# Second expert layer of a language-model tower: the first product as five rounded passes, with changed routing, entry and norms

## The edit

In the second expert loop, the first product is no longer two fp32 products per half of the columns, but five fp32r products. The gathered row is widened so that its last 64 channels stand twice; ScalarE copies the turned rows rounded (`x_hi`), VectorE takes the remainders, and the weights are split into a rounded part and its remainder (`prepare_wide`) while the routing runs. The second layer's routing computes its logits with the router weights held and 512 tokens streaming, and turns the 8-row result; the counts within a token block are joined into one product per eight blocks; the numbered marks move from GpSimd to ScalarE. In the second attention, the entry's norm, scale, shift and residual become two VectorE operations per block of rows and one GpSimd addition of beta to the residual's other term; two barriers before the loop go; the first norm of both attentions moves from GpSimd to VectorE, and in the first attention the root and norm of all sequences are issued eight steps earlier. The diff, cut to its core:

```diff
-    first, last = -66, SEQ_STEPS * (BATCH - 1) + 82
+    first, last = -74, SEQ_STEPS * (BATCH - 1) + 82
...
+                def first_norm():
+                    dve.wait_ge(s["rstd_done"], 2)
+                    for t in range(T):
+                        for to, channels in ((0, slice(0, DIM)), (DIM, slice(CA, DIM))):
+                            width = channels.stop - channels.start
+                            nc.vector.tensor_scalar(xn[:, t, to:to + width], hid[:, t, channels],
+                                                    mv[:, t, 0:1], rstd[:, t:t + 1], ALU.subtract, ALU.mult
+                                                    ).then_inc(s["norm_done"], 1)
...
-                    if (q := seq_at(n, -66)) is not None:
+                    if (q := seq_at(n, -74)) is not None:
                         moments(q)
                     if n == first:
                         low_weights()
+                        first_norm()
                         prepare()
...
-                    if (q := seq_at(n, -66)) is not None:
-                        normalize(q)
+                    if (q := seq_at(n, -74)) is not None:
+                        root(q)
+                        if q:
+                            normalize(q)
...
-        nc.vector.tensor_copy(b_one[CB:P, :], const["bias_rows"][CB:P, 0:1].broadcast_to([CB, SEQ]))
-        nc.vector.memset(minus[:, :].bitcast(F32), 0.0)
-        nc.gpsimd.memset(shift[:, :, :].bitcast(F32), 0.0)
-        nc.all_engine_barrier()
-        for at in (0, HALF):
-            nc.vector.memset(minus[at:at + 1, :].bitcast(F32), -1.0)
-        nc.all_engine_barrier()
-
...
-                def entry_norm(q, ts):
-                    dve.wait_ge(s["rstd3_done"], 2 * q + 2)
+                def entry_centre(q, ts):
                     dve.wait_ge(s["moments3_done"], T * (q + 1))
                     for t in ts:
                         rows = hid[:, q * T + t, :]
-                        nc.vector.tensor_scalar(rows, rows, mv3[:, t, 0:1], rstd3[:, t:t + 1],
-                                                ALU.subtract, ALU.mult).then_inc(s["normed3"], 1)
-
-                def entry_scale(q):
-                    dve.wait_ge(s["normed3"], T * (q + 1))
-                    rows = hid[:, q * T:(q + 1) * T, :]
-                    nc.vector.tensor_tensor(rows, rows, w["gamma"][:, :].unsqueeze(1).broadcast_to([P, T, DIM]),
-                                            ALU.mult).then_inc(s["scaled3"], 1)
-
-                def entry_residual(q):
+                        nc.vector.scalar_tensor_tensor(rows, rows, mv3[:, t, 0:1], w["gamma"][:, :],
+                                                       ALU.subtract, ALU.mult).then_inc(s["centred3"], 1)
+
+                def entry_finish(q, ts):
+                    dve.wait_ge(s["rstd3_done"], 2 * q + 2)
                     dve.wait_ge(s["shifted3"], q + 1)
-                    dve.wait_ge(s["entered"], 16 * (q + 1))
-                    rows = hid[:, q * T:(q + 1) * T, :]
-                    nc.vector.tensor_tensor(rows, z[:, :, :], rows, ALU.add).then_inc(s["hid_done"], 1)
+                    dve.wait_ge(s["centred3"], T * q + ts.stop)
+                    for t in ts:
+                        rows = hid[:, q * T + t, :]
+                        nc.vector.scalar_tensor_tensor(rows, rows, rstd3[:, t:t + 1], z[:, t, :],
+                                                       ALU.mult, ALU.add).then_inc(s["hid_done"], 1)
...
+                    if n == -22:
+                        first_norm()
...
-                    pool.wait_ge(s["scaled3"], q + 1)
-                    rows = hid[:, q * T:(q + 1) * T, :]
-                    nc.gpsimd.tensor_tensor(rows, rows, w["beta"][:, :].unsqueeze(1).broadcast_to([P, T, DIM]),
-                                            ALU.add).then_inc(s["shifted3"], 1)
+                    pool.wait_ge(s["entered"], 16 * (q + 1))
+                    nc.gpsimd.tensor_tensor(z[:, :, :], z[:, :, :],
+                                            w["beta"][:, :].unsqueeze(1).broadcast_to([P, T, DIM]), ALU.add
+                                            ).then_inc(s["shifted3"], 1)
...
+                    if n == -25:
+                        root(0)
+                    if (q := seq_at(n, -22)) is not None and q:
                         root(q)
                     for half, shift_by in enumerate((-20, -16)):
-                        if (q := seq_at(n, shift_by)) is not None:
+                        if (q := seq_at(n, shift_by)) is not None and q:
                             normalize(q, range(2 * half, 2 * half + 2))
...
+                    sp.dma_start(src[q * SEQ:(q + 1) * SEQ, DIM:DIM + CB].rearrange("(t p) c -> p t c", p=P),
+                                 hid[:, q * T:(q + 1) * T, CA:DIM]).then_inc(rows_sent, 16)
...
-            @block.gpsimd
-            def _(pool):
-                for c in range(CHUNKS):
-                    g = c % ROUNDS
-                    pool.wait_ge(s["tile_found"], c + 1)
-                    if c >= 2:
-                        pool.wait_ge(s["numbered"], c - 1)
-                    nc.gpsimd.tensor_tensor(
-                        numbered_mark[:, c % 2, :, :], tile_mark[:, c % 2, :, :],
-                        const["token"][:, g * G:(g + 1) * G].unsqueeze(2).broadcast_to([P, G, COLS]),
-                        ALU.mult).then_inc(s["tile_marked"], 1)
...
+                    else:
+                        nc.scalar.copy(lT[:, q % 2, :], ps_g[0:E, :]).then_inc(s["gate_done"], 1)
...
+                if split is not None:
+                    split["scalar_end"](act)
+                for c in range(CHUNKS):
+                    g = c % ROUNDS
+                    act.wait_ge(s["tile_found"], c + 1)
+                    if c >= 2:
+                        act.wait_ge(s["numbered"], c - 1)
+                    for i in range(G):
+                        at = g * G + i
+                        ins = nc.scalar.activation(numbered_mark[:, c % 2, i, :], tile_mark[:, c % 2, i, :], ACT.Copy,
+                                                   scale=const["token"][:, at:at + 1])
+                    ins.then_inc(s["tile_marked"], 1)
...
-                    nc.tensor.matmul(ps_g[0:GATE_HID, :], w["gate_a"][:, :], xTa[:, q % 2, :], start=True, stop=False)
-                    nc.tensor.matmul(ps_g[0:GATE_HID, :], w["gate_b"][:, :], xTb[:, q % 2, :], start=False,
+                    rows = GATE_HID if first_layer else E
+                    wa, wb = (w["gate_a"], w["gate_b"]) if first_layer else (w["router_a"], w["router_b"])
+                    nc.tensor.matmul(ps_g[0:rows, :], wa[:, :], xTa[:, q % 2, :], start=True, stop=False)
+                    nc.tensor.matmul(ps_g[0:rows, :], wb[:, :], xTb[:, q % 2, :], start=False,
                                      stop=True).then_inc(s["gate_in_psum"], 1)
...
-                            nc.tensor.matmul(lg, xTa[:, q % 2, tok], w["router_a"][:, :], start=True, stop=False)
-                            ins = nc.tensor.matmul(lg, xTb[:, q % 2, tok], w["router_b"][:, :], start=False, stop=True)
+                            ins = nc.tensor.transpose(lg, lT[:, q % 2, tok], const["ident"][0:E, 0:E])
...
+                    own = slice(r * G, (r + 1) * G)
+                    nc.tensor.matmul(ps_c[:, own.start * E:own.stop * E], before[:, :],
+                                     both[:, own, :].rearrange("p t e -> p (t e)"), start=False, stop=False)
                     for t in range(r * G, (r + 1) * G):
-                        nc.tensor.matmul(ps_c[:, t * E:(t + 1) * E], before[:, :], both[:, t, :], start=False, stop=False)
...
+            xs = sb("xs", [P, 16 * P], F32R)
+            x_hi = xs[:, 0:4 * P].rearrange("p (i k q) -> p i k q", i=2, k=2)
+            x_lo, x_one = (xs[:, at * P:(at + 2) * P].rearrange("p (i q) -> p i q", i=2) for at in (4, 6))
...
+                        if not first_layer:
+                            dve.wait_ge(s["x_hi_done"], j + 1)
+                            nc.vector.tensor_tensor(x_lo[:, j % 2, :], xT_ps[:, 0:P], x_hi[:, j % 2, 0, :].bitcast(F32),
+                                                    ALU.subtract).then_inc(s["xTa_done"], 1)
+                            both = x_hi[CB:P, j % 2, 1, :]
+                            nc.vector.tensor_tensor(both, xT_ps[CB:P, P:2 * P], both.bitcast(F32),
+                                                    ALU.subtract).then_inc(s["xTb_done"], 1)
+                            nc.vector.tensor_copy(x_one[0:CB, j % 2, :], x_hi[0:CB, j % 2, 1, :].bitcast(F32)
+                                                  ).then_inc(s["x_one_done"], 1)
+                            return
...
+                    def high_x(j):
+                        act.wait_ge(s["xT_in_psum"], j + 1)
+                        if j >= 2:
+                            act.wait_ge(s["hidden_in_psum"], NH * (j - 1))
+                            act.wait_ge(s["x_one_done"], j - 1)
```

(196 more changed lines are left out.)

74 lines of the change are left out of this document (46 added, 28 removed).

## The computation

```python
h = embedding[x] * column_scale                     # (8, 512, 192), x holds 8 x 512 token numbers
h = h + attn0(layernorm(h))                         # causal, 12 heads of 16, rotary
n = layernorm(h); h = h + layernorm(n + experts0(n)) * gamma + beta     # 8 experts, two of them for each token
h = h + attn1(layernorm(h))                         # 12 heads of 64, each scaled by a sum
h = h + experts1(layernorm(h))

def _L1_ffn_ref(x, router_w, w1, b1, w2, b2):       # experts1
    E, C, F, K = (8, 192, 768, 2)
    flat = x.reshape(-1, Cc)
    logits = flat @ router_w.T
    probs = jax.nn.softmax(logits.astype(jnp.float32), axis=-1)
    top_w, top_i = jax.lax.top_k(probs, K)
    top_w = (top_w / top_w.sum(-1, keepdims=True)).astype(x.dtype)
    out = jnp.zeros_like(flat)
    for e in range(E):
        w_e = jnp.sum(top_w * (top_i == e), axis=-1)[:, None]
        h = jax.nn.gelu(flat @ w1[e] + b1[e], approximate=False)
        out = out + w_e * (h @ w2[e] + b2[e])
    return out.reshape(B, T, Cc)
```

## The kernel as it stood

| | us |
|---|---|
| median of three runs | 2114.12 |
| lowest and highest of them | 2112.88, 2119.43 |
| the profiled execution, and its span in the trace | 2113.23, 2111.0 |
| TensorE busy in the span (granted clock 0.929 on average) | 1857.6 (88%) |
| VectorE, GpSimd, ScalarE busy | 1308.3, 1046.7, 773.2 |
| first routing: 520 to 530 us, TensorE busy, granted clock | 10.00, 1.00 |
| expert loop of the second layer: 1727 to 2050 us, TensorE busy, granted clock | 323.00, 1.00 |

### One profiled run, no edit

The page is one execution under the profiler, slowest core; times in us unless marked ns, Lnnn a source line. Parts: engine busy times, 40 slices in busy tenths (PEclk is TensorE's granted clock), DMA queues, the critical chain, the costliest instruction groups (busy, mean ns, idle before and its releaser), DMA issues. The chain is left out here.

```text
span 2111.0 us, 32147 instructions
## 1 busy us (share of the span) xinstructions
PE 1857.6 (88%) x10326; PEld 1307.8 (62%) x10326; DVE 1308.3 (62%) x3141; ACT 773.2 (37%) x1496; POOL 1046.7 (50%) x820
## 2 busy tenths in 40 slices
PE   3888888897778954999999999999996879999997
PEld 2666666674666743455555565555555767777776
DVE  3655555661568644788888989888763454444443
ACT  3344444454124322544444444454531012222221
POOL 5444444311153425867767686766551144444443
PEclk9899999998679986999999999999997579999999
DMA  3222222223222321000001000000003212222222
GB/s 92 54 57 62 64 61 69 61 54 118 42 65 73 91 65 38 9 20 13 27 12 31 22 25 22 18 9 9 9 16 157 84 23 37 39 38 37 37 39 25
DMA packets 80770, 96.27 MB, mean 46 GB/s; under 512 B 21117, under 2 KB 65570, under 8 KB 79587
## 3 DMA queue, kind: packets, MB, share of 16 engines
q1 hardware_dynamic: 58196, 63.35, 10.5%
q0 software_dynamic: 21648, 30.69, 7.5%
q10 hardware_dynamic: 768, 0.20, 0.0%
HBM read 48.05 MB, written 26.87 MB: 35 GB/s over the span
## 5 line engine op out<-in xcount | busy, mean ns | idle before, releaser
L244 DVE CUSTOM_DVE_ANT_0 a_junk<-a_scores,attn0.causal_wide 128x128 f32<-128x128 f32 (+3 forms) x384 | 180.7, 487 | 177.0 <-PE a_scores L634 176.1
L1007 POOL TENSOR_TENSOR c_sums<-c_sums,c_probs 128x1024 f32<-128x1024 f32 x96 | 229.7, 2392 | 120.8 <-ACT c_probs L1084 118.6
L1084 ACT ACTIVATE c_probs<-c_turned 128x1024 f32<-128x1024 f32 x192 | 197.0, 1026 | 227.5 <-PE c_turned L1243 227.5
L815 DVE TENSOR_REDUCE c_nmax<-c_scores 128x2 f32<-128x1024 f32 x192 | 230.7, 1201 | 63.4 <-PE c_scores L1229 61.6
L438 ACT ACTIVATE a_probs<-a_turned 128x512 f32<-128x512 f32 (+3 forms) x384 | 162.8, 441 | 206.7 <-PE a_turned L648 200.5
L1634 POOL DMA_INDIRECT out<-ffn_y,ffn_order x71 | 112.9, 1590 | 194.5 <-ACT ffn_y L1741 188.4
L1625 POOL DMA_INDIRECT ffn_x<-ffn_src,ffn_order x142 | 137.3, 967 | 121.4 <-DVE ffn_weight L1691 86.0
L841 DVE RECIPROCAL c_den<-c_den 128x128 f32<-128x128 f32 x192 | 179.3, 938 | 14.4 <-ACT c_den L1122 14.2
L1267 PE MATMUL c_y_ps<-c_probs,c_v 128*64 128x512 f32 x768 | 184.1, 600 | 0.2 <-ACT c_y L1124 0.2
L1670 DVE COPY ffn_mxTa<-ffn_mxT_ps 128x128 f32<-128x128 f32 x142 | 41.2, 290 | 212.6 <-PE ffn_mxT_ps L1762 212.6
L634 PE MATMUL a_scores<-a_k_stack,a_q_stack 97*128 97x128 f32 (+3 forms) x384 | 149.4, 395 | 14.7 <-DVE a_nmax L244 8.0
(11 more groups left out here) (291 smaller groups left out, 4396.1 us busy)
## 6 DMA issues: line engine op xcount, KB each, us to landing
ffn_y<-ffn_y SPq DMA_DIRECT2D x71, 96.0 KB
a_k_stack<-a_hi SPq DMA_DIRECT2D x48, 128.0 KB
a_q_stack<-a_hi SPq DMA_DIRECT2D x96, 64.0 KB
ffn_src<-hid SPq DMA_DIRECT2D x16, 384.0 KB, 3.2
ffn1.up<-in_L_up SPq DMA_DIRECT2D x1, 4608.0 KB, 28.4
a_k_stack<-a_lo SPq DMA_DIRECT2D x24, 128.0 KB
a_q_stack<-a_lo SPq DMA_DIRECT2D x48, 64.0 KB
ffn_acc<-hid SPq DMA_DIRECT2D x8, 384.0 KB, 2.6
```

The lines of the kernel that those rows point to most:

```text
L244: nc.vector.tensor_tensor_reduce(junk[:, m % 2, 0:(q + 1) * P], rows_ps[:, m % 2, 0:(q + 1) * P], w["causal_wide"][:, (T - 1 - q) * P:T * ...
L815: nc.vector.tensor_reduce(nmax[:, u % 2, t:t + T + 1:T], rows_ps[:, :, :], AX, ALU.max).then_inc(s["max_done"], 1)
L1007: nc.gpsimd.tensor_tensor(total, before, probs[:, u % 2, j, :, :], ALU.add).then_inc(s["summed"], 1)
L1084: nc.scalar.activation(probs[:, u % 2, j, :, :], cols_ps[:, :, :], ACT.Exp, scale=D1 ** -0.5).then_inc(s["exp_done"], 1)
```

## Measured

The changed kernel takes 1991.43 us, the median of four runs (1987.01 to 1995.12), against 2116.76 us before (median of four). The profiled executions took 1987.01 and 2113.23 us.

What follows compares the result with a forecast made beforehand. The prediction took TensorE to bound the second expert loop, where the change acts last. Its terms, 62 - 8 + 15 + 12 + 2 - 3 = 80 us, gave a forecast of 2034 us, range 2010 to 2066.

Steps and rivals of the forecast that it cites:

- earlier first norm: First attention: the first norm comes earlier; priced together with the marks on ScalarE at about 2 us gain.
- marks on ScalarE and the earlier first norm: Marks moved to ScalarE and the first norm made earlier: together about 2 us gain.
- 62 us less 8: Second expert loop: 0.87 us less a tile over 71 tiles gives 62 us; 8 us taken back for jitter in scatters.
- The mechanism: Second expert loop: ten rounded passes, 1.7 us, replace a 2.58 us first product, with TensorE the limit at 4.53 us a tile.
- The split of x: Second expert loop: one ScalarE copy and three VectorE operations, estimated 1.3 us, hidden beside 2.8 us of TensorE work.
- The 8 us: Second expert loop: taken back for jitter, as scatters waiting for each other's landing follow at 4.28 us, just under 4.53.
- The fear that scatters would take the pace: Second expert loop: scatters wait for each other's landing, 4.28 us apart at the tail, just under TensorE's 4.53 us a tile.
- forecast 15 us: Second attention's entry: dropped barriers, shorter entry and norm on VectorE bring the first normalized rows forward by some 15 us.
- TensorE's later work moves with it: Second attention: TensorE's work after the first normalized rows also comes forward by the entry's some 15 us.
- 12 us gain and up to 3 us loss: Second routing: wide products, joined counts and partly a better clock give 12 us; weight splitting hides or costs 3 us.
- The weight splitting: Second routing: splitting the weights hides under the chain of marks or costs 3 us.

## Review

### Why the prediction was wrong

The measured gain of 125 us has two main parts. The rounded passes shortened the second expert loop by 56 us, close to the forecast. The norm of the first attention, issued eight steps earlier for every sequence, gave 31 to 35 us, where the prediction had next to nothing: it named an "earlier first norm" and gave the other seven sequences no term. This is the step that failed.

**The first attention (forecast: "marks on ScalarE and the earlier first norm", about 2 us together; measured: 38 us to the end of the stage).** The prediction priced this part of the change as an earlier norm of the first sequence only, and that brought TensorE's first transposes forward by 3 us (22.8 instead of 26.0 us). But the eight steps hold for every sequence. In the kernel before, TensorE waited for GpSimd's norm in all eight sequences, 56.7 us in total, 20.9 us of it for the first; the other seven waits are 35.8 us, some 5 us each, since GpSimd started its 6.2 us of norm work too late: for sequence 1 at 55.37 us, 1.5 us before TensorE wanted the rows (idle from 56.85 us). With the norm put back at its old step, and everything else changed, seven waits of 35.9 us came back and the kernel took 2025.94 us instead of 1991.43. With the eight steps alone in the kernel before it took 2082.84 us instead of 2114.06. So the shift is worth 31 to 35 us by itself. In each of these comparisons TensorE's idle time behind the first transposes differed by 31 us (72 us with the old step, 41 us with the new one). Neither the first norm on VectorE nor the clock explains it: with the norm put back and the first norm on VectorE the stage ended at 514.5 us, as late as in the kernel before (513.9), and between the kernel before and the changed one TensorE's busy time (406.62 and 405.04 us) and its mean granted clock (0.93 of full speed, between the levels of 1.2 and 2.4 GHz) in this stage stayed the same. In the run with the norm put back the clock was 0.92 and the busy time 411.40 us, so some 6 us of its loss are busy time and not waiting. The trace of before had the answer: the list of who waited for the norm named these eight waits.

**The second expert loop (forecast 62 us less 8; measured 55.8 us).** The mechanism was right. Ten rounded passes, most of them 0.175 us apart and 1.90 us together (forecast 1.7), replaced four fp32 products of 0.645 us each, and a slot went from 5.40 to 4.59 us. The Trainium skill, page "FP8 and Floating Point Precision", section "TensorE Precision Notes", states that true fp32 takes four passes through the array; the trace agrees, with a ratio of 0.645 to 0.175, 3.7. The split of x was hidden behind the second product, as forecast: TensorE waited for it three times, 4.5 us in all. The 8 us were taken back for scatters that wait for each other, and that is not where they went: in the changed kernel GpSimd waited for a landing only four times, and the slot was 0.06 us longer than forecast, 4 us in 71 slots, by TensorE's own work. The fear that scatters would take the pace was nearly true: with two of the five passes left out, TensorE's slot took 4.32 us instead of the 3.90 that it needs by the pass times, 34 scatters waited for the landing of the one before, and the kernel ended only 8 us earlier.

**The second attention's entry (forecast 15 us; measured 17.4 us to the first transposes, 7.6 us to the first product, 16.1 us to the end of the stage).** The number is close, partly by luck. TensorE's wait for the first normalized rows fell from 44.82 to 27.18 us; 2.4 us of that lie ahead of the first gather, where the barriers were, and 15.2 us between it and the transposes. But the step "TensorE's later work moves with it" failed: TensorE then waited 11.60 us instead of 1.76 for the remainders of the turned rows, which VectorE made only after the sums of the next sequence, whose gathered rows it had to wait for (first from 752.6 to 757.1 us). Later in the stage 8.5 us came back. Six waits of 1.2 us, 7.2 us in total, for VectorE's remainder of q were gone; in the kernel before, the multiplication by gamma (2.94 us at 907.30 and 1003.94 us) ran just ahead of it. The prediction had no term for either. No run tried the barriers, the shorter entry and the norm on VectorE apart.

**The second routing (forecast 12 us gain and up to 3 us loss; measured 8.2 us gain).** The sum is close by luck, as both terms were too small. TensorE's part, from the first transpose to the last count, fell from 58 us (1617.5 to 1675.5) to 39.5 us (1555.5 to 1595.0): 18.5 us. The granted clock was 0.50 (1.2 GHz) from 1635 to 1676 us while the narrow pairs ran back to back (TensorE busy for 40.47 of these 41 us); with 512 columns streaming it was 1.00 (2.4 GHz) from 1570 to 1590 us. How the 18.5 us divide between wide products, joined counts and clock was not run. Against this, the way from the last count to the first mark grew from 4.2 us (to 1679.6) to 16.9 us (to 1611.9). The weight splitting did not hide there: with GpSimd's part cut to 8 of 768 columns, this chain was 12 us shorter. VectorE's short operations waited for GpSimd's long ones. The marks became 2.4 us shorter.

**The first routing (not in the forecast; measured 8.2 us).** The joined counts and the marks on ScalarE are in the shared function, so they act in the first routing too. The prediction gave this stage no term. By the traces 5.9 us lie ahead of the first mark, where the counts are, and 2.3 us behind it, where the marks are; no run tried the two apart.

The forecast sum with the first attention at its measured 38 us and the first routing at 8 us is 80 - 2 + 38 + 8 = 124 us, which hides that terms inside the entry and the second routing missed in opposite directions.

### What to carry to other kernels

When a change moves a producer in a loop by some steps, price it by the number of iterations: look up who waits for that producer, how often and how long, not only for the first time. Rows of small waits that recur (here 5 us, seven times) can be worth more than they look beside one large wait. When work is moved to an engine that was idle, look at what runs on VectorE at that moment: a long instruction on GpSimd can stretch a chain of short ones (here 12 us). When a first wait gets shorter, look at the next one: here 9.8 of 17.6 us came back in the wait behind it.

### What the runs showed of the hardware

While GpSimd ran its eight subtractions of weights in the second routing (1.81 us each, 14.1 us in all), VectorE operations with two operands in SBUF took 1.5 to 1.9 us instead of about 0.2 us, and so did short `tensor_scalar` operations within SBUF (1.63 us instead of 0.17 us), eight operations in all. A reciprocal kept its 0.34 us, and a `tensor_scalar` that reads the counts from PSUM took 0.15 us. The Trainium skill, page "SBUF — State Buffer", section "Who interferes with whom", states that VectorE and GpSimd share a port pair by an exclusive lock held for the whole instruction. The trace agrees: each stretched operation lasted about as long as one GpSimd instruction, and with that work cut down all were short again.

Scatters that wait for each other's landing started 4.2 to 4.3 us apart at the closest: some 1.6 us for the issue on GpSimd, then 2.7 us of waiting. The trace counts 3.5 us from issue to landing (median), which overlaps the issue.
